# A gated attention block and a ternary feed-forward block without tile operations on GpSimd, with the group scale less the magnitude formed in PSUM

## The chip, the cores and the metric

The kernel runs on all 8 cores of one Trainium2 chip. Each core works by itself on two of the 16 sequences; every core reads the same weights. The metric is the device time of one execution in microseconds (us), that of the slowest core.

## The reference

Input x is 16 x 256 x 256 (sequence, position, feature), float32. Two blocks follow each other, each with a residual and a layer norm:

```
t     = depthwise conv over positions, 3 taps, + conv_b
u, v  = x Wu^T + bu,  x Wv^T + bv                      (256 -> 256)
gates = sigmoid(relu(x Wg1^T + bg1) Wg2^T + bg2)       (256 -> 64 -> 256)
go    = cumsum over positions(u * gates) * (v * gates)
x     = layernorm(x + t + go Wu)

gate, up = split(x Wq_gu^T)                            (256 -> 2 x 1024)
h     = silu(gate) * up ;  hn = h / rms(h)
x     = layernorm(x + hn Wq_p^T)                       (1024 -> 256)

Wq = ternary_quant(W):   per group of 64 weights, in bf16
     scale = max(mean |w|, 1e-8);   q = clip(round(w / scale), -1, 1)
     Wq = w + (q * scale - w)
```

The weights are quantized anew in each execution, on each core: 6 tiles of 128 x 1024, c = 0 to 3 for gate and up, c = 4 and 5 for the projection.

## The kernel before

Everything is laid out with features on the partitions. A core holds two sequences (b = 0, 1), and each stage exists once for each. There is no loop at run time: each engine has a list of calls written out by hand, in which each call is one or a few instructions with waits on semaphores. An engine runs its list strictly in order, so a call that waits holds all behind it. What a list says about order is what sets the order of the work.

**Loads.** SyncE's queue brings `first` (x of sequence 0, Wg1, small vectors) and `wvT`; ScalarE's queue brings `second` (Wu, Wg2) and x of sequence 1; GpSimd's queue brings the six weight tiles `w_bf` (read as float32, cast to bf16 by the transfer), all issued at the start (L191).

**Attention part.** TensorE makes h1, the gates' inputs, u and v (float32 products, L745, L756, L762). ScalarE applies relu, tanh and biases. VectorE adds the two outer conv taps (L492, L499), forms the gated u (L506), its running sum (L512), the gated sum (L520) and the product with v (L527). TensorE then turns the conv result to token-major by a product with 4 times the identity (L788) and adds the product with Wu in the same PSUM bank (L795). VectorE takes statistics (L532, L537), ScalarE adds eps (L323), GpSimd raises to the power -0.5 (L219), VectorE makes the shift (L542), ScalarE normalizes (L312). TensorE turns the result (L808), and it is split in a high and a low float16 part (ScalarE L318, VectorE L548).

**Quantization**, for each tile c of 128 x 1024:

- magnitude `w_abs` (VectorE L449 or ScalarE L296);
- group means by a product with a 128 x 128 matrix that also spreads the mean to all 64 rows of a group (TensorE, L819, L832, 2 x 512 columns), copied out of PSUM to bf16 by ScalarE (L301, L306);
- floor of the scale (VectorE L460), scale less magnitude `w_rest` (VectorE L464), mask `w_keep` = rest < magnitude (VectorE L468);
- `w_mag` = magnitude + rest (GpSimd L201 for tiles 0 to 3, VectorE L472 for 4 and 5), `w_keep` = magnitude x mask (GpSimd L197 for tiles 0 to 3, VectorE L478 for 4 and 5);
- the sign put back, `w_q` (VectorE L483).

A bound on the hidden values' scale is made from all group means of the four gate-up tiles (L841, L580, L848, L585, L852, L366, GpSimd L207).

**Feed-forward part.** For each sequence, four pairs p: `gate_up` (TensorE L872, 16 products of 256 columns, float16 high and low part), silu (ScalarE L351), `make_h` (VectorE L560), rounding to float16 (ScalarE L356), its remainder (VectorE L567 or GpSimd L213, 4 each), squares (ScalarE L361) and their sum (VectorE L576). `down` (TensorE L892) multiplies with the projection. Then the sum of squares (L904), the root (GpSimd L223), the residual (VectorE L591), statistics, root (GpSimd L227), normalization (ScalarE L342 or VectorE L610) and the store by SyncE (L184). The first gate_up call waits for the high and low part of x1 of sequence 0, for tile 0's `w_q` and for the bound.

## Time and profile before

| what | value |
|---|---|
| median of 3 runs | 83.44 us (82.3 to 84.39) |
| the profiled execution, its own time | 82.75 us |
| its span on the slowest core (core 3), first to last instruction | 81.2 us |
| spans of the 8 cores | 77.4 to 81.2 us |
| mean granted TensorE clock of core 3 | 0.895 of full |

The profiled execution lies 0.7 us below the median of the runs and 1.55 us above its own span. The trace is of the slowest core. "Busy" counts the time in which an engine has an instruction under way; an instruction that is blocked after it has started counts as busy too.

### The profile page before, as it was taken

Reading aid. Unit: us, or ns where it says so; the run is one execution under the profiler, and the core shown is the slowest. Engines: PE = TensorE matmul, PEld = TensorE weight load, DVE = VectorE, ACT = ScalarE, POOL = GpSimd, SP = SyncE. Lnnn points to the kernel's source line nnn. Section 1 sums busy time; section 2 is a strip of 40 time slices with the busy share of each in tenths; the row PEclk is TensorE's granted clock in tenths of the full one; section 3 lists DMA queues with packets and bytes.
Section 4 is the critical chain, followed back from the end, with each engine's and each line's share of the span. In section 5 each row is a group of like instructions: output and inputs, shape, how many; then the busy total and the mean of one; then the engine's idle time right before and its main releaser. Section 6 shows DMA issues by size and latency. Waiting matters only on the chain.

```text
span 81.2 us, 1378 instructions; the slowest of 8 cores (77.4 to 81.2 us)
## 1 busy us (share of the span) xinstructions
PE 58.7 (72%) x380; PEld 45.6 (56%) x380; DVE 63.6 (78%) x116; ACT 35.5 (44%) x70; POOL 34.3 (42%) x35
## 2 busy tenths in 40 slices
PE   2903504999999429994065999999959999999200
PEld 2902100586866225782043987878848888979100
DVE  2401006699999999999999895989999999898940
ACT  0701500991954700613070330059888577933440
POOL 3980000064902963646991860041820500383640
PEclk9999999999999985799955555999999999999965
DMA  0699999971000000000000000000000000000025
GB/s 0 151 249 225 168 120 150 176 136 18 0 4 0 8 0 0 0 0 0 0 4 0 0 0 0 8 0 0 0 0 0 0 0 12 0 0 0 4 89 170
DMA packets 2023, 3.43 MB, mean 42 GB/s; under 512 B 224, under 2 KB 736, under 8 KB 2016
## 3 DMA queue, kind: packets, MB, share of 16 engines
q0 software_dynamic: 864, 1.57, 13.2%
q1 hardware_dynamic: 864, 1.12, 4.9%
q10 hardware_dynamic: 288, 0.66, 3.5%
q8 instruction: 3, 0.05, 0.2%
q14 instruction: 4, 0.03, 0.1%
HBM read 4.40 MB, written 0.52 MB: 61 GB/s over the span
## 4 chain that ended last, share of the span: by engine, by line
PE 43%; DVE 16%; issue 14%; DMA 14%; ACT 8%; POOLq 1%; DVEq 0%; ACTq 0%
DMA w_bf<-wffn 14%; PE ffn_banks L872 13%; PE bank L762 7%; PE bank L892 4%; PE bank L795 4%; PE bank L788 3%; DVE w_q L483 3%; DVE shift L542 2%; PE bank L756 2%; PE ffn_banks L819 2%; PE ffn_banks L762 2%; DVE w_keep L468 2%; ACT silu L351 2%; DVE sq_sum L576 2%; ACT sq L361 2%
## 5 line engine op out<-in xcount | busy, mean ns | idle before, releaser
L201 POOL TENSOR_TENSOR w_mag<-w_abs,w_rest 128x1024 bf16<-128x1024 bf16 x4 | 8.9, 2220 | 16.4 <-DVE w_rest L464 16.4
L872 PE MATMUL ffn_banks<-x1T_hi,w_q 128*128 128x256 f16 x64 | 14.3, 272 | 1.0 <-DVE x1T_lo L548 1.0
L872 PE MATMUL ffn_banks<-x1T_lo,w_q 128*128 128x256 f16 x64 | 14.3, 272 | 0.0
L213 POOL TENSOR_TENSOR hT_lo<-hT,hT_hi 128x512 f16<-128x512 f32 x4 | 5.0, 1245 | 12.3 <-ACT hT_hi L356 12.3
L197 POOL TENSOR_TENSOR w_keep<-w_mag,w_keep 128x1024 bf16<-128x1024 bf16 x4 | 9.4, 2340 | 1.8 <-DVE w_keep L468 1.8
L468 DVE TENSOR_TENSOR w_keep<-w_rest,w_abs 128x1024 bf16<-128x1024 bf16 x6 | 9.7, 1619 | 0.0
L795 PE MATMUL bank<-second_sb,goT 128*128 128x256 f32 x16 | 6.8, 591 | 2.5 <-DVE goT L527 2.5
L301 ACT ACTIVATE w_scale<-ffn_banks 128x1024 bf16<-128x1024 f32 x4 | 4.1, 1024 | 9.6 <-PE ffn_banks L819 9.6
L351 ACT ACTIVATE silu<-ffn_banks 128x512 f32<-128x512 f32 x8 | 4.7, 590 | 7.6 <-PE ffn_banks L872 7.6
L872 PEld LDWEIGHTS ffn_banks<-x1T_hi,w_q 128*128 128x128 bf16 x64 | 6.3, 98 | 2.3 <-issue 1.5
L892 PE MATMUL bank<-w_q,hT_hi 128*128 128x256 bf16 x32 | 7.4, 272 | 0.0
L892 PE MATMUL bank<-w_q,hT_lo 128*128 128x256 bf16 x32 | 7.4, 272 | 0.0
L795 PEld LDWEIGHTS bank<-second_sb,goT 128*128 128x128 f32 x16 | 4.9, 316 | 4.1 <-issue 3.1
L872 PEld LDWEIGHTS ffn_banks<-x1T_lo,w_q 128*128 128x128 bf16 x64 | 6.3, 98 | 0.8
L819 PE MATMUL ffn_banks<-w_abs,group_mean 128*128 128x512 bf16 x8 | 3.3, 500 | 4.0 <-DVE w_abs L449 4.0
L483 DVE SCALAR_TENSOR_TENSOR w_q<-w_bf,w_keep 128x512 uint32<-128x512 uint32 x6 | 6.1, 1013 | 0.0
L560 DVE SCALAR_TENSOR_TENSOR hT<-ffn_banks,alpha,silu 128x512 f32<-128x512 f32 x8 | 6.0, 745 | 0.1
L449 DVE TENSOR_SCALAR w_abs<-w_bf 128x1024 uint16<-128x1024 uint16 x4 | 1.7, 419 | 5.2 <-DMA w_bf<-wffn 5.2
L361 ACT ACTIVATE sq<-hT 128x512 f32<-128x512 f32 x8 | 5.0, 625 | 0.9 <-DVE hT L560 0.9
L219 POOL TENSOR_TENSOR rstd<-veps,minus_half 128x2 f32<-128x2 f32 x2 | 2.2, 1096 | 7.4 <-ACT veps L323 7.4
L356 ACT ACTIVATE hT_hi<-hT 128x512 f16<-128x512 f32 x8 | 5.0, 621 | 0.6 <-DVE hT L560 0.6
L464 DVE TENSOR_TENSOR w_rest<-w_scale,w_abs 128x1024 bf16<-128x1024 bf16 x6 | 5.0, 837 | 0.0
(110 smaller groups left out, 130.4 us busy)
## 6 DMA issues: line engine op xcount, KB each, us to landing
w_bf<-wffn POOLq DMA_DIRECT2D x6, 256.0 KB, 12.8
out<-out_tok SPq DMA_DIRECT2D x4, 128.0 KB, 1.8
second_sb<-second ACTq DMA_DIRECT2D x1, 384.0 KB, 6.6
first_sb<-first SPq DMA_DIRECT2D x1, 327.5 KB, 6.1
xT_second<-x ACTq DMA_DIRECT2D x1, 256.0 KB, 8.3
wvT_sb<-wvT SPq DMA_DIRECT2D x1, 256.0 KB, 7.9
```

What stands on the lines that cost most here:

```text
L197: nc.gpsimd.tensor_tensor(w_keep[:, c], w_mag[:, c], w_keep[:, c], ALU.mult).then_inc(w_kept_made[c], 1)
L201: nc.gpsimd.tensor_tensor(w_mag[:, c], w_abs[:, c], w_rest[:, c], ALU.add).then_inc(w_mag_made[c], 1)
L213: nc.gpsimd.tensor_tensor(hT_lo[:, b, p], halves(hT[:, g % RING]), hT_hi[:, b, p], ALU.subtract).then_inc(h_lo[g], 1)
L351: nc.scalar.activation(silu[:, g % RING], ffn_banks[:, g % 2, 0], ACT.Silu).then_inc(silu_made, 1)
L361: nc.scalar.activation(sq[:, b, p], hT[:, g % RING], ACT.Square).then_inc(sq_made[g], 1)
L468: nc.vector.tensor_tensor(w_keep[:, c], w_rest[:, c], w_abs[:, c], ALU.is_lt).then_inc(w_mask_made, 1)
L483: nc.vector.scalar_tensor_tensor(w_q[:, c].bitcast(U32), w_bf[:, c].bitcast(U32), 0x80008000, w_keep[:, c].bitcast(U32), ALU.bitwise_and, ...
L560: nc.vector.scalar_tensor_tensor(hT[:, g % RING], ffn_banks[:, g % 2, 1], alpha[:, 0:1], silu[:, g % RING], ALU.mult, ALU.mult).then_inc(h ...
L762: last = nc.tensor.matmul(dst[:, m], w[:, k, m * P:(m + 1) * P], a[:, k], start=(k == 0), stop=(k == KD - 1))
L795: last = nc.tensor.matmul(ps_ytok[t], goT[:, b, k, t * P:(t + 1) * P], wuT[:, k], start=False, stop=(k == KR - 1))
L872: last = nc.tensor.matmul(halves(ffn_banks[:, g % 2, s])[:, kk], w[:, kd, s, kk * P:(kk + 1) * P], part[:, b, kd], start=(kd == 0 and part ...
L892: last = nc.tensor.matmul(ps_down[b][t], part[:, b, p, kk, t * P:(t + 1) * P], w[:, (p % 2) * 2 + kk], start=(p == 0 and kk == 0 and part ...
```

## The change

- Loads: all plain loads go through SyncE's queue, in the order x and Wu of feature half 0, of half 1, then Wg1, Wg2 and the small vectors, then x of sequence 1, then Wv. GpSimd issues weight tile 0, then makes three constants, then issues tiles 1 to 5.
- GpSimd keeps the loads, the constants and the small powers (128 x 1 and 128 x 2). All w_mag, w_keep and hT_lo are made by VectorE.
- Group means go to 32 rows of PSUM for each 512 columns (`group_mean` is 128 x 32), up to four side by side in one bank. ScalarE copies the bank once (4 copies in all), VectorE floors it once (4 floors in all). TensorE then spreads the scale over 128 rows and subtracts the magnitude in the same bank (`spread`, `neg_ident`: 2 products of 512 columns for each half tile, 24 in all), and ScalarE copies the result out as `w_rest` (12 copies).
- h1 and the gates' inputs are made as two 64-wide products side by side, on the two halves of the positions.
- The conv result is turned by a transpose instead of a product with 4 times the identity; the factor 4 goes into the conv weights.
- All eight PSUM banks are handed out call by call, the silu and h buffers are no longer a ring of 4, eps is added by VectorE, and each engine has a new order of calls.

```
 @block.sync
-            sp.dma_start(first[:], d_first).then_inc(first_in, 16)
-            sp.dma_start(wvT[:], d_wv).then_inc(wv_in, 16)
+            for k in range(KD):
+                sp.dma_start(xu[:, k], d_xu[k]).then_inc(xu_in[k], 16)
+            sp.dma_start(rest_in[:], d_rest).then_inc(rest_landed, 16)
+            sp.dma_start(x_second[:], d_x1).then_inc(x1_in, 16)
+            sp.dma_start(wvT[:], d_wv).then_inc(wv_in, 16)
 @block.gpsimd
-            for c in range(Q):
-                load_weights(c)
-            (identities) magnitude(0) keep(0) magnitude(1) keep(1) magnitude(2) root1(0) keep(2) magnitude(3)
-            hidden_scale() keep(3) root1(1) split_h(0,0) split_h(0,1) split_h(0,3) split_h(1,2)
+            load_weights(0)
+            pool.wait_ge(consts_dve, 4)
+            (affine_select of ident, neg_ident, spread)
+            for c in range(1, Q):
+                load_weights(c)
+            root1(0) root1(1) hidden_scale()
             root_rms(0) root_rms(1) root2 x4
 @block.scalar
-            act.dma_start(second[:], d_second).then_inc(second_in, 16)
-            act.dma_start(xT[1], d_x1).then_inc(x1_in, 16)
-            def round_scale(c): ... w_scale[:, c] <- ps_mean (128 x 1024), and round_scale_late (128 x 512)
+            def round_scales(i, bank):
+                act.wait_ge(mean_mm[i], len(SCALED[i]))
+                rows = 2 * QUAD * len(SCALED[i])
+                nc.scalar.activation(w_scale[0:rows, i], psum[0:rows, bank], ACT.Copy)
+            def rest_of(c, s, bank):
+                act.wait_ge(w_diff_mm[c], s + 1)
+                nc.scalar.activation(w_rest[:, c, s * BANK:(s + 1) * BANK], psum[:, bank], ACT.Copy)
+            bias_u(0) relu_h1(0) conv_middle(0) conv_middle(1) tanh_gates(0) bias_u(1) relu_h1(1)
+            magnitudes(1) tanh_gates(1) round_scales(0) magnitudes(3) round_scales(1) rest_of(0,0) rest_of(0,1)
+            magnitudes(5) rest_of(1,0) rest_of(1,1) round_scales(2) round_scales(3) rest_of(2,0) rest_of(2,1)
+            normalize1(0,0) normalize1(0,1) rest_of(3,0) normalize1(1,0) rest_of(3,1) round_x1(0) rest_of(5,0)
+            floor_top() normalize1(1,1) rest_of(4,0) scale_eps() rest_of(4,1) rest_of(5,1) silu_gate(0,0)
+            ...
 @block.vector
-            def rest(c): w_rest[:, c] = w_scale[:, c] - w_abs[:, c]
+            def floor_scales(i):
+                dve.wait_ge(scale_copied[i], 1)
+                nc.vector.tensor_single_scalar(w_scale[0:rows, i], w_scale[0:rows, i], SCALE_FLOOR, ALU.max)
+            magnitudes(0) add_left_tap(0) add_left_tap(1) add_right_tap(0) add_right_tap(1) gate_u(0)
+            running_sum(0) magnitudes(2) gate_sum(0) gate_u(1) times_v(0,0) running_sum(1) floor_scales(0)
+            times_v(0,1) floor_scales(1) gate_sum(1) top_of_partition() times_v(1,0) magnitudes(4) times_v(1,1)
+            mask(0) stats_y(0,0) magnitude(0) stats_y(0,1) keep(0) aggregate_y(0) stats_y(1,0) add_eps1(0)
+            give_sign(0) stats_y(1,1) mask(1) aggregate_y(1) magnitude(1) add_eps1(1) shift_y(0) keep(1)
+            floor_scales(2) mask(2) give_sign(1) floor_scales(3) shift_y(1) magnitude(2) top_of_all() keep(2)
+            mask(3) split_x1(0) magnitude(3) give_sign(2) keep(3) magnitude(4) give_sign(3) mask(5) make_h(0,0)
+            split_x1(1) mask(4) split_h(0,0) keep(4) make_h(0,1) magnitude(5) make_h(0,2) add_square(0,1) keep(5)
+            make_h(0,3) give_sign(4) split_h(0,1) make_h(1,0) split_h(0,2) make_h(1,1) give_sign(5)
+            ... split_h(1,1) split_h(0,3) split_h(1,2) split_h(1,3) add_ffn(0,1) ...
 @block.tensor
+            def group_means(c, bank):
+                for s in range(2):
+                    j = 2 * SCALED[SET[c]].index(c) + s
+                    nc.tensor.matmul(psum[j * QUAD:(j + 1) * QUAD, bank], group_mean[:],
+                                     w_abs[:, c, s * BANK:(s + 1) * BANK], tile_position=(0, j * QUAD))
+            def scale_less_magnitude(c, s, bank):
+                pe.wait_ge(scale_floored[SET[c]], 1)
+                nc.tensor.matmul(psum[:, bank], spread[0:rows, j], w_scale[0:rows, SET[c]], start=True, stop=False)
+                nc.tensor.matmul(psum[:, bank], neg_ident[:], w_abs[:, c, s * BANK:(s + 1) * BANK],
+                                 start=False, stop=True).then_inc(w_diff_mm[c], 1)
-            warm_up(24)
+            warm_up(40)
+            u_first(0) u_first(1) h1(0) gate(0) u_second() h1(1) v(0) gate(1) conv_turned(0,*) group_means(0)
+            v(1) conv_turned(1,*) group_means(1) group_means(2) all_means() scale_less_magnitude(0,*)
+            uv(0,0) scale_less_magnitude(1,0) uv(0,1) uv(1,0) uv(1,1) scale_less_magnitude(1,1)
+            group_means(4) group_means(3) group_means(5) turn_top() scale_less_magnitude(2,*) (3,*)
+            turn_x1(0) scale_less_magnitude(5,*) (4,0) spread_top() (4,1)
+            gate_up(0,0) turn_x1(1) gate_up(0,1) gate_up(0,2) gate_up(0,3) gate_up(1,0) ... gate_up(1,3)
+            down and square_sums
```

`SCALED = ((0,), (1, 2), (3,), (4, 5))` says which tiles share a bank of means; `hold_clock` (12 filler products in the middle) is gone; the order of the stores is (0,1), (0,0), (1,0), (1,1).

## Rows read from the trace of the kernel before

**Rows 1.** the page's head and its busy times (us, share of the span, instructions)

```profile
span 81.2 us, 1378 instructions; the slowest of 8 cores (77.4 to 81.2 us)
PE 58.7 (72%) x380; PEld 45.6 (56%) x380; DVE 63.6 (78%) x116; ACT 35.5 (44%) x70; POOL 34.3 (42%) x35
```

**Rows 2.** stretches: us, busy us of each engine (x instructions), PEclk, DMA share, GB/s

```profile
12.70:46.97 34.27, 26.43 (x130) 18.86 (x131) 33.31 (x46) 14.31 (x26) 18.86 (x10) 0.85 0.17 28
...
50.65:75.95 25.30, 23.88 (x213) 20.56 (x211) 23.94 (x43) 16.04 (x34) 8.23 (x8) 1.00 0.01 2
```

**Rows 3.** groups of VectorE instructions, shapes apart: busy us, mean ns of one

```profile
L468 DVE TENSOR_TENSOR w_keep<-w_rest,w_abs 128x1024 bf16<-128x1024 bf16 x6 | 9.7, 1619 | 0.0
...
L483 DVE SCALAR_TENSOR_TENSOR w_q<-w_bf,w_keep 128x512 uint32<-128x512 uint32 x6 | 6.1, 1013 | 0.0
...
L492 DVE SCALAR_TENSOR_TENSOR convT<-xT_second,first_sb,convT 128x255 f32<-128x255 f32 x2 | 2.7, 1412 | 0.0
...
L512 DVE TENSOR_TENSOR_SCAN cumT<-restart,ugT 128x512 f32<-128x512 f32 x2 | 2.4, 1213 | 0.0
...
L492 DVE SCALAR_TENSOR_TENSOR convT<-first_sb,convT 128x255 f32<-128x255 f32 x2 | 0.9, 480 | 0.0
```

**Rows 4.** VectorE and GpSimd in order of time: start us, us, engine, line

```profile
26.32 2.60 DVE L468 TENSOR_TENSOR w_keep<-w_rest,w_abs 128x1024 bf16<-128x1024 bf16 x1
...
37.80 1.21 DVE L512 TENSOR_TENSOR_SCAN cumT<-restart,ugT 128x512 f32<-128x512 f32 x1
...
38.94 2.00 DVE L542 SCALAR_TENSOR_TENSOR shift<-mom,rstd 128x2 f32<-128x2 f32 x1
...
25.94 2.43 POOL L201 TENSOR_TENSOR w_mag<-w_abs,w_rest 128x1024 bf16<-128x1024 bf16 x1 [3.41 <-DVE w_rest L464]
...
37.24 1.23 POOL L219 TENSOR_TENSOR rstd<-veps,minus_half 128x2 f32<-128x2 f32 x1 [1.91 <-ACT veps L323]
38.44 2.48 POOL L197 TENSOR_TENSOR w_keep<-w_mag,w_keep 128x1024 bf16<-128x1024 bf16 x1
```

**Rows 5.** two VectorE instructions in order of time, for their start-to-start distance

```profile
61.98 0.68 DVE L567 TENSOR_TENSOR hT_lo<-hT,hT_hi 128x512 f16<-128x512 f32 x1
62.59 0.68 DVE L478 TENSOR_TENSOR w_keep<-w_mag,w_keep 128x1024 bf16<-128x1024 bf16 x1
```

**Rows 6.** TensorE in order of time

```profile
16.23 3.70 PE L762 MATMUL bank<-first_sb,second_sb 128*128 128x256 f32 x8
19.77 0.60 PE L819 MATMUL ffn_banks<-w_abs,group_mean 128*128 128x512 bf16 x2
20.20 1.89 PE L762 MATMUL ffn_banks<-xT_second,second_sb 128*128 128x256 f32 x8
...
53.92 0.27 PE L872 MATMUL ffn_banks<-x1T_hi,w_q 128*128 128x256 f16 x1
54.03 0.27 PE L872 MATMUL ffn_banks<-x1T_lo,w_q 128*128 128x256 f16 x1
```

**Rows 7.** a stretch of 2 us after TensorE had stood still

```profile
40.00:42.00 2.00, 0.78 (x5) 0.38 (x6) 2.00 (x3) 0.96 (x3) 2.00 (x2) 0.55 0.00 0
```

**Rows 8.** loads: the page's queues and issues, and VectorE's wait for the first weights

```profile
q0 software_dynamic: 864, 1.57, 13.2%
...
q10 hardware_dynamic: 288, 0.66, 3.5%
...
w_bf<-wffn POOLq DMA_DIRECT2D x6, 256.0 KB, 12.8
...
xT_second<-x ACTq DMA_DIRECT2D x1, 256.0 KB, 8.3
...
12.72 0.43 DVE L449 TENSOR_SCALAR w_abs<-w_bf 128x1024 uint16<-128x1024 uint16 x1 [5.18 <-DMA w_bf<-wffn]
```

**Rows 9.** one ScalarE copy out of PSUM, and VectorE's last addition in order of time

```profile
L306 ACT ACTIVATE w_scale<-bank 128x512 bf16<-128x512 f32 x4 | 2.4, 592 | 1.2 <-PE bank L832 1.2
...
75.95 0.47 DVE L591 SCALAR_TENSOR_TENSOR z<-bank,rms_inv,x_tok 128x256 f32<-128x256 f32 x1
```

More of the change, by code:

```diff
@@ new lines, in _ @@
+            add_eps1(1)
+            shift_y(0)
+            keep(1)
+            floor_scales(2)
+            mask(2)
+            give_sign(1)
+            floor_scales(3)
+            shift_y(1)
+            magnitude(2)
+            top_of_all(4)
+            keep(2)
+            mask(3)
+            split_x1(0, 1)
+            magnitude(3)
+            give_sign(2)
+            keep(3)
+            magnitude(4)
+            give_sign(3)
+            mask(5)
+            make_h(0, 0, 2)
+            split_x1(1, 4)
@@ L838, in all_means @@
+            def all_means(bank):
+                for c in range(QGU):
+                    pe.wait_ge(w_abs_made[c], 1)
                 for c in range(QGU):
@@ L970, in build_program @@
+            down(1, 2, 0, 5)
+            down(1, 3, 0, 5)
+            down(1, 1, 1, 0)
+            down(1, 2, 1, 0)
+            down(1, 3, 1, 0)
     return nc
```

1064 lines of the change are left out of this document (522 added, 542 removed).

## The prediction

> **What bounds the kernel now.** I read the page's busy times first, then the stretches, then the groups of VectorE instructions, and last VectorE and GpSimd in order of time.
>
> The page gives VectorE the most busy time, 63.6 of 81.2 us, TensorE 58.7 and GpSimd 34.3 [rows 1]. The stretches say where: from the first weights to the end of VectorE's split of x1 (12.70 to 46.97), VectorE is busy 33.31 of 34.27 us and TensorE 26.43; from the first gate_up product on (50.65 to 75.95), TensorE is busy 23.88 of 25.30 us [rows 2]. So VectorE's list sets when gate_up starts, and TensorE with VectorE close behind sets the rest.
>
> Much of VectorE's time is not work. Masks (L468) of one shape take 1619 ns in the mean, but instructions of this width take 0.68 us where nothing disturbs them [rows 3, 5]. Beside GpSimd in order of time the reason is plain: the mask at 26.32 takes 2.60 us while GpSimd makes a w_mag from 25.94 to 28.37, and a shift on 128 x 2 elements starts at 38.94, takes 2.00 us and ends at 40.94, when GpSimd's w_keep ends (38.44 + 2.48 = 40.92) [rows 4]. VectorE stands blocked behind GpSimd's tile operations. In the stretch to 46.97 that is: masks 9.7 - 6 x 0.68 = 5.6 us; the four outer taps of sequence 1 4 x (1.412 - 0.48) = 3.7 (L492, and L499 alike); the first w_q, some 1.5 of the 6.1 - 6 x 0.68 = 2.0 in its group; the shift 1.85. Sum 12.6 us [rows 3, 4].
>
> **The change, part by part.**
>
> *VectorE up to x1's split.* 33.3 - 12.6 = 20.7 us of real work remain [rows 2]. Two starts of neighbours lie 0.61 us apart [rows 5], so I count 0.60 for a two-input tile operation. Out go five rests (3.0), five floors (1.7 by 0.34 each), one magnitude (0.34); in come three w_mag, three w_keep and one w_q more (4.2), four small floors (1.0), the second sequence's statistics, eps and shift, which today lie behind this point (1.3). The floors, magnitudes and small ones are estimates from their own durations less the same overlap of 0.07. Net +1.5, so 22.2 us, with 1.0 us of idle as in the stretch of today (34.27 - 33.31) 23.2.
>
> *When it starts.* Today VectorE's preparation is over at 12.72 - 5.18 = 7.54, and it waits 5.18 us for weight tile 0 [rows 8]. Now it waits for small vectors, third in the one queue, for tile 0, and for ScalarE's conv middle of sequence 0. A load is 144 packets, nine for each of 16 engines (288 for two, 864 for six); one takes 0.035 x 81.2 x 16 / 288 = 0.158 us on ScalarE's queue and 0.132 x 81.2 x 16 / 864 = 0.198 us on GpSimd's [rows 8]. The same bytes now come in 45 packets an engine instead of 36, so 0.126 us each. Today x of sequence 1 lands near 9.8 (1.5 + 8.3); four plain loads (5.7 us) leave 1.9 us of the 7.6 since 2.2 for weights, ten packets to 36. With one plain queue instead of two beside it, I give the weights twice that share: the small vectors land at 2.2 + 27 x 0.126 + 15 x 0.198 = 8.6, x of sequence 1 at 10.7. Bounds: 7.3, as `first` today, and 10.9, if weights and plain loads take turns one for one (27 x 0.324 + 2.2); x of sequence 1 then at 13.9. Tile 0 has its queue to itself while GpSimd makes constants, so it lands between 6 (nine of its packets among 16 others) and 12.7 as today; I take 9. ScalarE then does u's bias, relu and the middle taps, about 2.3 us, so VectorE's unbroken work starts at 11.0. With 23.2 us, gate_up starts at 34.2 instead of 50.65.
>
> *Scale less magnitude on TensorE.* 24 products of 512 columns. Two such took (20.20 - 19.77) = 0.43 us [rows 6], so 5.1 us more on TensorE; hold_clock goes. All TensorE work between the warm-up (40 products, to about 6) and gate_up: u and v 32 x 0.216, h1 and gates 3.4, turning 1.6, means 2.6, the bound 1.4, scale less magnitude 5.1, uv 16 x 0.216: 24.5 us, 0.216 from 1.73 us for 8 in the third of these rows [rows 6] (row of 20.20, less its last one's tail). There are 28.2 us for it (6 to 34.2), so VectorE's list hides it. If the cover goes, it costs what the work lies over 28 us.
>
> *ScalarE.* Twelve copies of 0.59 us [rows 9] in, four of 1.02 and four of 0.59 out, and four small ones in. 35.5 us today in all [rows 1], some 37 now, spread over a shorter span: 18 of the 24 us up to x1's split. It hides, if the order holds.
>
> *The clock.* TensorE runs at either of two levels: eight pieces took 3.70 us at 16.23 and 1.89 at 20.20 [rows 6], that is 1.2 and 2.4 GHz, and after a pause of 3 us the granted clock was 0.55 [rows 7]. A longer warm-up that runs into the first products, and a fuller list, should keep it up; I charge one trough of 3 us, 1.5 us. Bounds: 0, and see the first rival.
>
> *From gate_up on.* The same products: 8 x 16 x 0.109 + 16 x 4 x 0.109 = 21.0 us (0.109 between starts [rows 6]), square sums and x1's second turn 2.6: near the 23.9 busy us of today, which I take [rows 2]. Today's 1.4 us of waits I leave out. VectorE has 12 quantization operations left, x1's second split, 8 make_h, 8 split_h (four come from GpSimd) and 6 additions, 38 at 0.60 to 0.66: 21.5 us from 33.9, done at 56.4 with 1 us of idle, before TensorE (59.6). Then the last addition and what follows: 81.20 - 75.95 = 5.25 us today [rows 9]; eps by VectorE instead of ScalarE saves a handover, 0.3: 5.0.
>
> *GpSimd's small powers stay.* Two 128 x 2 powers now run amid VectorE's list. The scan at 37.80 took 1.21 us while such a power ran from 37.24 to 38.47 [rows 4]; the two scans average 1.213 us [rows 3], so the other took as long, and I charge nothing.
> The Trainium skill (SBUF — State Buffer, "SBUF: two separate sides") says that the port pair of VectorE and GpSimd is locked for a whole instruction and that the loser fully blocks; the w_keep at 38.44 agrees, the power does not. By that rule two powers of about 1.1 us could cost 2.2 us, and the time would be 68.4.
>
> Sum: 34.2 + 1.5 + 23.9 + 5.0 = 64.6 us of span. The profiled execution's own time lies 1.55 us above its span (82.75 and 81.2), so 66.2, which I round to 66.0. The median of the runs shown is 83.44, 0.7 above that execution, so the forecast is some 20% below either.
>
> **The rivals.**
>
> *A, slower: TensorE stays at 1.2 GHz ahead of gate_up.* The same 24.5 us become 49, from 6 to 55; gate_up starts at 55.0 instead of 35.7: 66.2 + 19.3 = 85.5 us. It decides against the change once 74% of this work runs at the lower level (18.1 of 24.5 us). For it: 24 products more, no fillers, the drop at 40 [rows 7], low durations at 16.23 [rows 6]. Against: the list is dense, and after today's drops the clock came back while TensorE worked.
>
> *A', half of it.* 12.2 us of the work at the lower level: 24.5 + 12.2 from 6 on, 42.8 instead of 35.7: 73.3 us.
>
> *B, the loads.* Weights and plain loads take turns one for one: x of sequence 1 at 13.9, 3.2 us later, all of VectorE's list with it: 69.4 us. For it: tile 0 waits alone and the plain loads have one queue. Against: today the weights got few turns.
> The Trainium skill (DMA: Bandwidth & Descriptors, "Queues, rings and completion order") states that each engine goes round between the queues that have work, a packet at a time; that is this rival. The trace bears it out in part, with ten packets to 36 on two queues.
>
> *C, the gain isn't there.* VectorE stays blocked though GpSimd has only small powers; then its list keeps the 12.6 us: 78.8 us. Against: the shift that ended with GpSimd's w_keep [rows 4].
>
> **How the numbers follow.** Forecast 0.60, A 0.04, A' 0.15, B 0.17, C 0.04. 66.0 us is the likeliest. The forecast's own range reaches from 61.5 (no trough, vectors at 7.3, x1 early, no waits) to 68.5; up to 73.5 it takes in B and A'. Outside lie A, C and some of both edges, under 0.2. Faster by over 2% (about what a measurement of this kernel can tell from no change) is all but A and part of what I have not thought of: 0.94; within 2% 0.02; slower 0.04.
>
> **What would show each step.** VectorE's masks at 0.68 us throughout; busy near 57 us in all; GpSimd with no tile operation; the first gate_up product at 33 to 37 us; TensorE nearly unbroken from there for 24 us; gate_up's 256-column products 0.109 us apart. Wrong would be: u or uv pieces at 0.45 us for long (A), the middle taps later than 12 (B), VectorE waiting for w_rest while ScalarE is late with its copies (an order that does not fit).

## The result, and the profile after

The changed kernel takes 71.47 us (median of 9 runs, 70.28 to 76.84), the kernel before 82.96 us (10 runs) beside it: ratio 0.8515, 95% interval 0.8451 to 0.8578. The forecast was 66.0 us in a range from 61.5 to 73.5. The profiled execution took 70.28 us, with a span of 68.7 us, 1.6 us less; against the forecast of 66.2 for such an execution 4.1 us are missing. A ratio with an interval is taken over undisturbed executions alone, those without one half of the chip at a lower clock and a longer time, so 0.8515 is not 71.47/82.96, which is 0.861.

The page of the kernel after, its head, busy times and granted clock, which answer to [rows 1]:

```profile
span 68.7 us, 1494 instructions; the slowest of 8 cores (66.0 to 68.7 us)
PE 54.1 (79%) x414; PEld 42.0 (61%) x416; DVE 51.5 (75%) x127; ACT 37.3 (54%) x74; POOL 13.8 (20%) x22
...
PEclk9999999999999999996589999999999999999955
```

VectorE is down from 63.6 to 51.5 busy us although it now has 127 instructions for 116, GpSimd from 34.3 to 13.8. Groups of VectorE instructions by form, which answer to [rows 3]:

```profile
L404 DVE TENSOR_TENSOR w_keep<-w_rest,w_abs 128x1024 bf16<-128x1024 bf16 x6 | 4.1, 689 | 0.5 <-ACT w_rest L241 0.3
L416 DVE SCALAR_TENSOR_TENSOR w_q<-w_bf,w_keep 128x512 uint32<-128x512 uint32 x6 | 4.1, 682 | 0.0
...
L451 DVE TENSOR_TENSOR_SCAN cumT<-restart,ugT 128x512 f32<-128x512 f32 x2 | 2.4, 1220 | 0.1
...
L433 DVE SCALAR_TENSOR_TENSOR convT<-xT_second,conv_by,convT 128x255 f32<-128x255 f32 x2 | 0.9, 481 | 0.1
```

The mask is at 689 ns for 1619, `w_q` at 682 for 1013, the taps of sequence 1 at 481 for 1412. None of these groups is stretched any more.

The stretches from the first tap to the first gate_up product, and from there to the end of TensorE's work, on the slowest core (6) and on core 4 (columns as in [rows 2]):

```profile
12.34:36.34 24.00, 21.79 (x139) 13.66 (x140) 22.90 (x53) 15.98 (x31) 2.15 (x2) 0.93 0.23 38
36.34:61.00 24.66, 23.70 (x213) 20.77 (x211) 22.43 (x40) 16.09 (x34) 4.82 (x3) 1.00 0.01 2
```

```profile
11.27:34.13 22.86, 20.79 (x140) 12.99 (x140) 21.97 (x52) 16.19 (x32) 2.46 (x3) 1.00 0.30 48
34.13:58.30 24.17, 23.49 (x212) 20.77 (x212) 23.15 (x40) 15.85 (x34) 4.49 (x3) 1.00 0.01 2
```

gate_up starts at 36.34 where it started at 50.65 [rows 2]. VectorE is busy 21.97 of 22.86 us on core 4; seven cores have this 22.86 us. On core 6 alone it is 24.00, and its mean clock is 0.93.

Not all of the 14.3 us were VectorE's. In the kernel before, its split of x1 ended at 46.97, and gate_up began 3.7 us later, behind work of TensorE for sequence 1. On seven cores of the changed kernel gate_up follows the split within 0.28 us. The two rows of before, and one of after from core 4, in order of time:

```profile
46.28 0.69 DVE L548 TENSOR_TENSOR x1T_lo<-bank,x1T_hi 128x512 f16<-128x512 f32 x1 [0.22 <-ACT x1T_hi L318]
...
47.41 3.40 PE L795 MATMUL bank<-second_sb,goT 128*128 128x256 f32 x8
```

```profile
34.13 0.27 PE L786 MATMUL banks<-x1T_hi,w_q 128*128 128x256 f16 x1 [0.28 <-DVE x1T_lo L488]
```

What came just before gate_up on core 6, TensorE in order of time, and two stretches of 2 us:

```profile
31.01 0.37 PE L754 MATMUL banks<-w_scale,spread 64*128 64x512 bf16 x1 [1.29 <-DVE w_scale L399]
31.31 0.61 PE L755 MATMUL banks<-w_abs,neg_ident 128*128 128x512 bf16 x1
```

```profile
32.00:34.00 2.00, 2.00 (x7) 1.16 (x7) 1.94 (x7) 1.70 (x4) 0.00 (x0) 0.50 0.00 0
34.00:36.00 2.00, 1.96 (x8) 0.90 (x8) 1.84 (x4) 1.15 (x2) 0.00 (x0) 0.81 0.00 0
```

TensorE waited 1.29 us for VectorE to floor tile 3's scale (all eight cores do), then core 6 ran at 0.50 of the full clock, 1.2 GHz, to about 34.7.

The tail, VectorE and GpSimd in order of time, answering to the last of [rows 9]:

```profile
55.74 2.49 DVE L498 TENSOR_TENSOR hT_lo<-hT,hT_hi 128x512 f16<-128x512 f32 x4
58.97 0.88 DVE L513 SCALAR_TENSOR_TENSOR z<-banks,rms_inv,x_tok 128x256 f32<-128x256 f32 x2 [0.73 <-POOL rms_inv L196]
...
62.45 0.48 DVE L513 SCALAR_TENSOR_TENSOR z<-banks,rms_inv,x_tok 128x256 f32<-128x256 f32 x1
63.55 0.16 DVE L531 SCALAR_TENSOR_TENSOR shift<-mom,rstd 128x1 f32<-128x1 f32 x1 [0.61 <-POOL rstd L200]
```

```profile
55.71 3.74 POOL L196 TENSOR_TENSOR rms_inv<-rms_base,minus_half 128x2 f32<-128x2 f32 x2 [18.16 <-ACT rms_base L307]
62.38 1.06 POOL L200 TENSOR_TENSOR rstd<-veps,minus_half 128x1 f32<-128x1 f32 x2 [2.93 <-DVE veps L526]
```

TensorE ends at 60.93, but the last addition starts only at 62.45, and 6.25 us follow it: 7.8 us from TensorE's end to the span's, for which the forecast had 5.0. VectorE's 0.61 us before the shift is a wait for two roots (GpSimd's `x2`), though it needs one. And the start, VectorE in order of time, answering to the last of [rows 8]:

```profile
10.06 0.17 DVE L557 TENSOR_SCALAR bg_half<-rest_sb 128x2 f32<-128x2 f32 x1 [5.80 <-DMA rest_sb<-gate_and_small]
...
12.34 0.88 DVE L433 SCALAR_TENSOR_TENSOR convT<-xu_sb,conv_by,convT 128x255 f32<-128x255 f32 x2 [1.30 <-ACT convT L277]
```

The queues of core 6 from 0 to 10 us (packets, MB, share of 16 engines; q1 is the plain queue, q0 that of the weights), and the page's issue of x of sequence 1, which was issued at 2.4 us:

```profile
q1 hardware_dynamic: 691, 1.21, 45.4%
q0 software_dynamic: 191, 0.36, 28.2%
...
xT_second<-x SPq DMA_DIRECT2D x1, 256.0 KB, 8.0
```

So the open questions were: which part of the change carries the 11.5 us, and what the 4.1 us are that the forecast lacked (the start, the clock and the tail are its candidates).

### The profile page after: what moved, and what is told of

It is laid out like the page before. It is cut to its first block, busy times and chain, and to the rows that moved or that the text cites. A ratio compares the mean times of both kernels' runs of the same rounds, so it can differ in the third digit from the quotient of the medians.

```text
span 68.7 us, 1494 instructions; the slowest of 8 cores (66.0 to 68.7 us)
## 1 busy us (share of the span) xinstructions
PE 54.1 (79%) x414; PEld 42.0 (61%) x416; DVE 51.5 (75%) x127; ACT 37.3 (54%) x74; POOL 13.8 (20%) x22
## 4 chain that ended last, share of the span: by engine, by line
PE 38%; issue 17%; DVE 16%; DMA 12%; ACT 6%; POOL 3%; SPq 1%; POOLq 1%; DVEq 1%; ACTq 0%
DMA rest_sb<-gate_and_small 12%; PE banks L684 8%; PE banks L798 7%; PE banks L728 5%; DVE hT L493 5%; PE banks L754 4%; PE banks L755 4%; DVE sq_sum L508 3%; DVE hT_lo L498 2%; PE banks L714 2%; ACT w_rest L241 2%; POOL alpha L188 2%; POOL rstd L200 2%; DVE w_q L416 2%; PE banks L722 1%
## 5 line engine op out<-in xcount | busy, mean ns | idle before, releaser
L786 PE MATMUL banks<-x1T_hi,w_q 128*128 128x256 f16 x64 | 14.1, 273 | 0.0
L786 PE MATMUL banks<-x1T_lo,w_q 128*128 128x256 f16 x64 | 14.1, 272 | 0.0
L241 ACT ACTIVATE w_rest<-banks 128x512 bf16<-128x512 f32 x12 | 6.9, 594 | 4.5 <-PE banks L755 3.3
L798 PE MATMUL banks<-w_q,hT_hi 128*128 128x256 bf16 x32 | 7.2, 272 | 0.7 <-DVE hT_lo L498 0.7
L798 PE MATMUL banks<-w_q,hT_lo 128*128 128x256 bf16 x32 | 7.2, 272 | 0.0
L786 PEld LDWEIGHTS banks<-x1T_lo,w_q 128*128 128x128 bf16 x64 | 6.3, 98 | 0.8
L786 PEld LDWEIGHTS banks<-x1T_hi,w_q 128*128 128x128 bf16 x64 | 6.3, 98 | 0.8
L493 DVE SCALAR_TENSOR_TENSOR hT<-banks,alpha,silu 128x512 f32<-128x512 f32 x8 | 5.9, 742 | 0.0
L498 DVE TENSOR_TENSOR hT_lo<-hT,hT_hi 128x512 f16<-128x512 f32 x8 | 5.2, 680 | 0.0
L755 PE MATMUL banks<-w_abs,neg_ident 128*128 128x512 bf16 x11 | 4.9, 445 | 0.2 <-issue 0.2
## 6 DMA issues: line engine op xcount, KB each, us to landing
w_bf<-wffn POOLq DMA_DIRECT2D x6, 256.0 KB, 10.8
```

The source lines that it names most:

```text
L241: nc.scalar.activation(w_rest[:, c, s * BANK:(s + 1) * BANK], psum[:, bank], ACT.Copy).then_inc(w_rest_made[c], 1)
L493: nc.vector.scalar_tensor_tensor(hT[:, b, p], psum[:, bank], alpha[:, 0:1], silu[:, p], ALU.mult, ALU.mult).then_inc(h_made[b], 1)
L498: nc.vector.tensor_tensor(hT_lo[:, b, p], halves(hT[:, b, p]), hT_hi[:, b, p], ALU.subtract).then_inc(h_lo[b], 1)
L755: nc.tensor.matmul(psum[:, bank], neg_ident[:], w_abs[:, c, s * BANK:(s + 1) * BANK], start=False, stop=True).then_inc(w_diff_mm[c], 1)
L786: last = nc.tensor.matmul(halves(psum[:, (gate_bank, up_bank)[s]])[:, kk], w[:, kd, s, kk * P:(kk + 1) * P], part[:, b, kd], start=(kd == ...
L798: last = nc.tensor.matmul(psum[:, bank, 0:D], part[:, b, p, kk, t * P:(t + 1) * P], w[:, (p % 2) * 2 + kk], start=(p == 0 and kk == 0 and ...
```

## The experiments

Times are medians of all executions; "before" is the kernel before, run beside each group of kernels on its chip (81.2 to 82.0 us in them, 82.96 beside the changed kernel). So I compare across groups by the ratio of medians, which is 0.861 for the changed kernel. Where the runs gave a ratio with an interval, it is compared with the 0.8515. The new orders as a whole, the two halves of h1 and the transposes were not tested by themselves.

**e1: GpSimd makes `w_mag` and `w_keep` of tiles 0 to 3 again, all else as after** (the four `hT_lo` stay with VectorE).

```diff
-            nc.vector.tensor_tensor(w_mag[:, c], w_abs[:, c], w_rest[:, c], ALU.add)    # c = 0..3
+            nc.gpsimd.tensor_tensor(w_mag[:, c], w_abs[:, c], w_rest[:, c], ALU.add)
-            nc.vector.tensor_tensor(w_keep[:, c], w_mag[:, c], w_keep[:, c], ALU.mult)
+            nc.gpsimd.tensor_tensor(w_keep[:, c], w_mag[:, c], w_keep[:, c], ALU.mult)
```

> The kernel after with one part undone: w_mag and w_keep of tiles 0 to 3 are again made by GpSimd (8 tile operations), everything else as after. Theory (VectorE stood blocked behind GpSimd's tile operations): VectorE loses 8 x 0.60 = 4.8 us of its own work, but its two-input instructions beside GpSimd's 2.1 to 2.5 us operations grow from 0.68 us to as much as 2.6, 8 to 12 us in all before gate_up, and signs wait for GpSimd; time 76 to 80 us. Rival (the gain came from the new orders, the load order and TensorE's part): VectorE has less to do and the time stays within 1 us of the kernel after, 70 to 72 us.

80.93 us (79.31 to 81.43) beside 81.99 of before, 0.987: all but 1 us of the gain is gone, slightly more than the theory gave. VectorE and GpSimd in order of time on the slowest core:

```profile
31.39 2.27 DVE L420 TENSOR_TENSOR w_keep<-w_rest,w_abs 128x1024 bf16<-128x1024 bf16 x1
...
33.91 2.02 DVE L495 TENSOR_SCALAR veps<-mom 128x2 f32<-128x2 f32 x1
...
38.09 2.00 DVE L499 SCALAR_TENSOR_TENSOR shift<-mom,rstd 128x2 f32<-128x2 f32 x1 [0.48 <-POOL rstd L192]
```

```profile
30.99 2.12 POOL L205 TENSOR_TENSOR w_mag<-w_abs,w_rest 128x1024 bf16<-128x1024 bf16 x1
33.80 2.11 POOL L209 TENSOR_TENSOR w_keep<-w_mag,w_keep 128x1024 bf16<-128x1024 bf16 x1 [0.69 <-DVE w_keep L420]
...
37.95 2.11 POOL L205 TENSOR_TENSOR w_mag<-w_abs,w_rest 128x1024 bf16<-128x1024 bf16 x1
```

Adding eps to 128 x 2 numbers takes 2.02 us and ends at 35.93, as GpSimd's `w_keep` does (33.80 + 2.11 = 35.91). The same operation with nothing beside it takes 0.15. Two things come on top of this. VectorE waits 4.3 us in all for GpSimd's `w_keep` before it can give signs, and TensorE waits 5.4 us at one place for the floor of tile 3's scale. Between 31 and 36 us all eight cores fall to 1.2 GHz, and gate_up starts at 41.4 to 43.9 us. On four cores of the eight the clock had not fallen at the start too: there it is 30.0 us from the first tap to gate_up instead of 22.86, and from there to TensorE's end 26.5 to 26.9 instead of 24.1. So 7.2 us of the loss lie ahead of gate_up and some 2.5 behind it.

**e2 and e8: the kernel before with GpSimd's tile operations on VectorE, nothing else.**

```diff
         # in GpSimd's list
-            magnitude(0)
-            keep(0)
...
-            split_h(1, 2)
         # in VectorE's list, each behind what it needs
+            magnitude(0)
...
+            keep(0)
...
+            split_h(1, 2)
```

> The kernel before with one part of the change alone: all w_mag, w_keep and hT_lo on VectorE, called in its list where their inputs are ready; loads, TensorE's list and all else as before. Theory: 12.6 us of blocking go, 8 x 0.60 = 4.8 us of work come ahead of gate_up, so gate_up starts some 7 us earlier; after it VectorE has four splits more (2.4 us) with some 1.7 us of blocking gone; time 75 to 78 us, that is half of the change's gain. Rival (the part matters only with the new orders): within 1 us of before.

> The kernel of e2_before_without_gpsimd_tiles once more, for an undisturbed profile: 78.8 to 79.9 us again. Theory for why moving GpSimd's tiles to VectorE alone gave only 2 us: VectorE takes over 12 operations of 0.6 us (7.2 us) and 4 splits, so it is busy without pause and gate_up still begins after 43 us, now by VectorE's own sum, with no operation over 1.2 us there. Rival: something other than VectorE is late (ScalarE's copies, the loads), and VectorE shows over 4 us of waits between 13 us and gate_up.

e2: 79.6 us (four executions, the profiled one of 138.0 us, which is not read, the others 78.8 to 79.9), ratio 0.9789 (0.9645 to 0.9934). e8, the same kernel once more: 78.89 us, one execution. So this part alone gives some 2 us, less than the 4 to 7 expected of it. Where the rest went is in e8's profile, core 4, a stretch and VectorE in order of time:

```profile
50.00:60.00 10.00, 8.59 (x54) 6.64 (x55) 4.98 (x9) 2.69 (x6) 0.00 (x0) 0.66 0.00 1
```

```profile
56.83 0.75 DVE L548 SCALAR_TENSOR_TENSOR hT<-ffn_banks,alpha,silu 128x512 f32<-128x512 f32 x1 [4.08 <-ACT silu L339]
```

```profile
PE bank L892 <- DVE hT_lo L555: 3.6, 1, 3.6
```

On this core gate_up starts at 39.69, where it was 47.79 before: 8.1 us won, by VectorE, as forecast. But from there to TensorE's end it takes 30.3 us instead of 25.1 (27.3 to 30.4 on the eight cores). The old order has a `down` product wait for a remainder that VectorE now reaches late (TensorE waits 3.6 us, the last fence, in the view of waits). TensorE's clock then falls (0.66 in the mean over 10 us), silu comes late, and VectorE stands still for 4.08 us. On this core 5.1 of 8.1 us are given back in the next stage. My expectation for e8, gate_up after 43 us with VectorE full, was wrong; the wait sits behind gate_up's start and not ahead of it.

**e7: scale less magnitude back on VectorE, all else as after.**

```diff
-            scale_less_magnitude(c, s, bank)          # TensorE, 24 products; narrow averages
+            floor(c)                                  # VectorE, w_scale 128x1024 max 1e-8
+            rest(c)                                   # VectorE, w_rest = w_scale - w_abs
```

> The changed kernel without its second part: scale less magnitude is formed on VectorE again (a full-size floor of 128x1024 and a subtraction per tile, from a scale that TensorE has averaged into all 128 rows with one product per half), and TensorE makes neither the narrow averages nor the 24 products; GpSimd still has no tile operation. VectorE gets 6 floors of about 0.34 and 6 subtractions of 0.60 us for 4 narrow floors of 0.25: 4.6 us more work; TensorE loses 12 x 0.42 = 5 us ahead of gate_up. Theory: VectorE's unbroken work sets the start of gate_up, so gate_up begins 3.5 to 5 us later (38 to 40 us), and the time is 3.5 to 4.7 us above the changed kernel's: 75 to 76 us, ratio 0.90 to 0.92. Rival: TensorE's part ahead of gate_up is what counts and VectorE has slack; time within 1 us of the changed kernel's 71.5, ratio 0.85 to 0.87.

75.15 us beside 81.16: 3.7 us above the changed kernel's 71.47, and 0.926 for 0.861 by the ratios, which is 5.3 us. The theory's range in us holds; the ratio lies just above its 0.92. The view of stretches on core 0 (one of three whose clock did not also fall at 11 us), from the first tap to gate_up, from there to TensorE's end, and six us around the start of gate_up:

```profile
10.82:37.10 26.28, 17.77 (x116) 11.91 (x115) 24.89 (x56) 14.82 (x30) 2.76 (x3) 0.89 0.27 41
37.10:62.94 25.84, 25.75 (x212) 22.15 (x212) 24.90 (x44) 15.41 (x31) 3.74 (x2) 0.91 0.01 2
```

```profile
32.00:38.00 6.00, 3.30 (x12) 1.43 (x10) 5.35 (x12) 4.41 (x10) 1.02 (x1) 0.50 0.00 0
```

Ahead of gate_up it is 26.28 us for 22.86, 3.4 more, of which VectorE's own work is 2.9 (24.89 for 21.97). From there to TensorE's end it is 25.84 for 24.14, 1.7 more, and that was not foreseen: with fewer products TensorE is busy only 17.77 of 26.28 us and waits once for 3.2 us. All eight cores fall to 1.2 GHz between 29 and 33 us, this one until 41.8, so that the first gate_up products are slow; of the changed kernel's eight cores, one fell. The two parts, 5.1 us, are near the 5.3 of the ratios. So the 24 products, which rival A charged with bringing the low clock, did the reverse: they took work from VectorE and left TensorE no long pause.

**e3: waits by place in the order.** In the changed kernel, sequence 0's second half is handled first, but its steps wait for a count of t + 1.

```diff
+        def nth(b, t):
+            return (TT - t) if b == 0 else t + 1
-                dve.wait_ge(down_mm[b], t + 1)
+                dve.wait_ge(down_mm[b], nth(b, t))        # and so in the tail's other waits
```

> The kernel after with one edit in the last stage: sequence 0's tokens are handled in the order t = 1, t = 0, but the waits ask for t + 1 events, so the first of them waits for both. Here each wait asks for as many events as its place in the order. In the trace of the kernel after VectorE idles 0.61 us for the second power at 63.55. Theory (this wait is on the chain that ends last): 0.5 to 0.8 us faster than the kernel after. Rival (the last sequence's own products and statistics set the end): no change, under 0.2 us.

69.6 us (68.16 to 70.08), ratio 0.8386 (0.8275 to 0.8498), 1.5% below the changed kernel's, though the intervals overlap. By the medians the gain is 1 us, somewhat more than the 0.5 to 0.8 expected. The tail shows it without doubt. From TensorE's end to the span's end it is now 5.3 to 6.4 us on the eight cores, for 7.7 to 8.1 in the changed kernel. So 1.5 to 2 us of the 2.8 us by which the tail was larger than forecast are waits for the wrong count.

What is left shows on cores 4 to 7, whose clock is full from gate_up to TensorE's end (on cores 0 to 3 it stands at 0.81 from about 45 to 56 us, and TensorE takes 25.0 us or more there instead of 24.14). TensorE ends at 58.00 on core 4, and VectorE in order of time:

```profile
56.03 0.88 DVE L516 SCALAR_TENSOR_TENSOR z<-banks,rms_inv,x_tok 128x256 f32<-128x256 f32 x2 [0.73 <-POOL rms_inv L199]
...
58.82 0.48 DVE L516 SCALAR_TENSOR_TENSOR z<-banks,rms_inv,x_tok 128x256 f32<-128x256 f32 x1
```

The last addition is still 0.82 us late. VectorE had waited 0.73 us for GpSimd's root of the mean square and is busy without a pause from there on. What follows the last addition is 5.03 us, as forecast.

That root took 1.04 us in the kernel before (the second one 0.69), and e3 shows by chance when it is slow. GpSimd and VectorE in order of time on core 0, then GpSimd on core 4:

```profile
54.64 0.88 POOL L199 TENSOR_TENSOR rms_inv<-rms_base,minus_half 128x2 f32<-128x2 f32 x1 [18.71 <-ACT rms_base L310]
...
54.28 2.49 DVE L501 TENSOR_TENSOR hT_lo<-hT,hT_hi 128x512 f16<-128x512 f32 x4
57.36 0.92 DVE L516 SCALAR_TENSOR_TENSOR z<-banks,rms_inv,x_tok 128x256 f32<-128x256 f32 x2 [0.59 <-PE banks L801]
```

```profile
52.78 3.73 POOL L199 TENSOR_TENSOR rms_inv<-rms_base,minus_half 128x2 f32<-128x2 f32 x2 [18.16 <-ACT rms_base L310]
```

A run of four splits of h (two inputs from SBUF each, 2.49 us) stands beside the root in both. Where the root started 0.36 us into it, it took 0.88 us; where it started together with it (VectorE's run began at 52.81 on core 4), 3.08 (the 3.73 hold the second root's 0.68 too), and it ended 0.56 us behind the last split. In the changed kernel all eight cores have the second case. The Trainium skill (SBUF — State Buffer, "SBUF: two separate sides") has a VectorE operation with two inputs from SBUF and a GpSimd operation that reads it exclude each other for a whole instruction. The 3.08 us agree with that, the 0.88 us beside the same splits do not. What the slow root costs is not measured: on core 0, with the fast root, the addition waited 0.59 us all the same, but for TensorE's `down`, which the clock of 0.81 had made late. On the cores at full clock `down` was done when VectorE's splits were, so the slow root's 0.73 us go into the time there nearly whole; that is an estimate, as no run has a fast root at full clock in this order.

**e4: the gate weights with small vectors, and x of sequence 1, on ScalarE's queue.**

```diff
-            sp.dma_start(rest_in[:], d_rest).then_inc(rest_landed, 16)
-            sp.dma_start(x_second[:], d_x1).then_inc(x1_in, 16)
+            act.dma_start(rest_in[:], d_rest).then_inc(rest_landed, 16)
+            act.dma_start(x_second[:], d_x1).then_inc(x1_in, 16)
```

> The kernel after with one part undone: the small vectors with the gate weights, and x of sequence 1, go through ScalarE's queue, x with Wu and Wv stay on SyncE's. Theory B (one plain queue gets fewer turns beside the weights, and the small vectors stand third in it): they land near 7.3 instead of 9.95 us, VectorE's unbroken work starts 1.5 to 2.5 us earlier, time 1 to 2 us less. Rival (the engines move the same bytes, the first need is x and Wu, or tile 0 that lands near 9.8): small vectors earlier but tile 0 or u later, time within 0.5 us of the kernel after.

70.41 us (68.91 to 72.13) beside 81.99, 0.859 for the changed kernel's 0.861, within the 0.5 us of the rival. The vectors land at 4.6 us on core 4 instead of 8.9 (4.3 to 7.3 on the eight cores instead of 8.9 to 10.3), and VectorE waits for the next thing, here in order of time on core 4:

```profile
10.07 0.43 DVE L393 TENSOR_SCALAR w_abs<-w_bf 128x1024 uint16<-128x1024 uint16 x1 [4.96 <-DMA w_bf<-wffn]
```

Tile 0 lands at 10.0, for 8.6 on this core of the changed kernel, and the taps start at 10.5 to 12.5 (11.3 to 12.7 in the changed kernel). Putting one load forward moves the wait to another, and makes that one later. The four cores of e4 at full clock have spans of 65.1 to 66.8 us (mean 66.0), the changed kernel's seven without a fall 66.0 to 67.3 (mean 66.7); so the second queue may be worth some 0.7 us, which the medians do not tell.

**e5 and e6: the floor of tile 3's scale earlier, and later.** On e3; in e5 ScalarE's squaring of alpha moves back as well.

```diff
             aggregate_y(1)
+            floor_scales(2)          # e5: here
             magnitude(1)
...
             keep(1)
-            floor_scales(2)
             mask(2)
+            floor_scales(2)          # e6: here
```

> On top of the waits by place (e3_tail_counts), two moves in hand-written orders: VectorE floors the scale of tile 3 before the magnitude of tile 1, not after its keep (about 1.3 us earlier), and ScalarE squares alpha after the first square of h, not ahead of the last two copies of tiles 4 and 5. Theory: on all eight cores of the changed kernel TensorE stood still 1.3 us for that floor, and on the cores whose granted clock then fell (one of eight there, four of eight in e3_tail_counts) gate_up began 1.1 to 1.9 us later after the taps than on the others (24.0 to 24.5 instead of 22.9 us). Without the pause no core falls to the low clock before gate_up, gate_up begins 22.3 to 22.9 us after the taps on every core, VectorE's 1.3 us wait for the copy of tile 4 is under 0.5 us, and the slowest core is 1.5 to 2.5 us faster than in e3_tail_counts: ratio to the kernel before about 0.815 (69.6 us became 67.5 to 68). Rival: the fall has nothing to do with this pause; it comes on some cores as before, and the time stays within 0.5 us of e3_tail_counts.

> e3_tail_counts with the floor of tile 3's scale put the other way, behind the mask of tile 2: TensorE's pause of 1.3 us becomes about 1.9 us. Theory (the pause brings the fall of the clock): the granted clock falls to its lower level between 30 and 36 us on more than four cores, up to all eight, and gate_up begins over 24 us after the taps there. Rival (no connection): the share of cores with the fall stays at one to four of eight, and gate_up moves by the 0.6 us at most.

e5: 68.17 us beside 81.16 (0.840); e6: 70.74 us. In e5 the pause of 1.3 us is gone (at most 0.3 is left of it), as is VectorE's 1.3 us wait for the copy of tile 4, and no core has a low clock between 30 us and gate_up. But the time gained little over e3 (0.840 for 0.849), for the fall came at another place, on four cores. TensorE in order of time on core 1 and on core 0:

```profile
9.60 0.66 PE L708 MATMUL banks<-xu_sb,rest_sb 128*64 128x128 f32 x8 [2.47 <-DMA rest_sb<-gate_and_small]
...
11.61 3.57 PE L687 MATMUL banks<-xT_second,xu_sb 128*128 128x256 f32 x8
```

```profile
9.65 0.66 PE L708 MATMUL banks<-xu_sb,rest_sb 128*64 128x128 f32 x8 [1.46 <-DMA rest_sb<-gate_and_small]
...
11.60 1.99 PE L687 MATMUL banks<-xT_second,xu_sb 128*128 128x256 f32 x8
```

The same eight products take 3.57 and 1.99 us. Six kernels have this start (the changed kernel, e1, e3, e5, e6, e7). In them the clock fell at 11 to 12 us on 18 of 48 cores, and TensorE had stood still there for 1.9 to 3.0 us; on the 30 others for at most 2.4 us. In e5 a fall here costs 1.6 us ahead of gate_up (24.5 instead of 22.86 after the taps).

e6 decided little: with a pause of 2.2 us (not 1.9) three of eight cores fell, between 31 and 35 us, where the theory wanted over four and the rival one to four. Taken together the runs say more. With the pause of 1.3 us (the changed kernel, e3, e4) 5 of 24 cores fell between 30 and 35 us; with 2.2 us 3 of 8; without it (e5, e9, e10, e11, e12) 0 of 40; with 5.4 us (e1) and with 3.2 us (e7) 8 of 8 each. So the pause brings this fall; what decides on which core it comes is open.

**e9, e11, e12: the early pauses.** e9 is e5 with e4's queues; e11 is e5 with 28 products of zeros in the pause; e12 is e9 with such products in three places.

```diff
-            warm_up(40, 0)
+            warm_up(48, 0)           # e12
             u_first(0, 0)
+            warm_up(16, 2)           # e12
             u_first(1, 0)
+            warm_up(28, 2)           # e11 alone
             h1_products(0, 2)
+            warm_up(10, 3)           # e12
             gate_products(0, 3, 4)
```

> e5_floor_and_eps_earlier with the two loads on ScalarE's queue of e4_two_plain_queues. The gate weights and small vectors land at about 4.6 us instead of 10, so TensorE no longer stands still 2.1 to 3 us for them, which is what the four cores with a clock fallen at 11 to 15 us had in common in e5 (there gate_up began 24.5 us after the taps instead of 22.85). Theory: neither fall is left on any core, gate_up begins 33.3 to 35.3 us (22.9 after taps at 10.5 to 12.4, which still wait for tile 0), all spans are 63.5 to 66 us and the time is 66 to 67.2 us, ratio about 0.81. Rival: the time is set by when tile 0 and the later tiles land, on the shared DMA engines, and by falls to 0.81 of the full clock that e4 showed at 16 to 21 us; time 67.5 to 68.5 as in e5.

> e5_floor_and_eps_earlier with 28 more products of zeros behind u's products, in TensorE's pause for the gate weights (1.5 us of work, 0.06 us each; they write a bank that h1 overwrites). Loads stay in one queue. Theory: the pause is 0 to 1.5 us instead of 1.5 to 3, the clock falls on no core at 11 to 15 us (four of eight in e5), gate_up begins 22.85 us after the taps on every core, the slowest core has a span of 64.5 to 65.5 us and the time is 66.3 to 67.2 us. Rival: the fall is not brought by the pause; some cores fall as before and the time stays at 68.2 us.

> e9_moves_and_queues, the best so far, with more products of zeros on TensorE in its early pauses: 48 and not 40 ahead of u, 16 between u's two halves (their inputs land 0.5 to 1.2 us apart there) and 10 ahead of the gate products (0.6 to 0.75 us wait for h1). One core of eight in e9 fell to the low clock from 8.9 to 15.7 us and had a gate_up start 3.2 us later than the other cores (37.3 instead of 33.0 to 34.7), and so the whole span of 67.1 us. Theory: with the pauses filled no core falls, all spans are 63 to 64.7 us and the time is 65.3 to 66.3 us, ratio 0.80 to 0.81. Rival: the falls come on some core in most executions whatever fills the pauses, as in e11 (one of eight); the median stays at 67 to 68 us.

e9: 67.15 us, ratio 0.8204 (0.8058 to 0.8351). Seven of eight cores have spans of 62.9 to 64.5 us; core 1 has 67.1, and its clock had fallen at 8.7 us, after pauses of 0.47 and 1.20 us for x. e11: 68.05 us, ratio 0.8374 (0.8269 to 0.8478): one core of eight fell at 11.3 us, after a pause of 1.2 us, and set the time, so the median stayed. There the theory held for seven cores and failed for the metric. e12: 66.66 us, ratio 0.8177 (0.8135 to 0.8219), in its profile with no fall on any core ahead of TensorE's end. Spans and mean clocks of its cores:

```profile
core 0: 63.5 us, clock 0.993
core 1: 64.6 us, clock 0.991
...
core 6: 64.8 us, clock 0.975
core 7: 64.5 us, clock 0.977
```

This has the lowest median, and its interval lies clear below the changed kernel's; it overlaps e9's, so the fillers' own share is not shown. One of its six executions took 72.8 us, with mean clocks of 0.83 and 0.84 on cores 4 and 5 and 0.97 or more on the others: the fillers do not exclude every fall. The median is above the 65.3 to 66.3 that I gave; the taps still start at 10.8 to 12.3 only.

**e10: the taps ahead of tile 0.**

```diff
-            magnitudes(0)
             add_left_tap(0)
...
             add_right_tap(1)
+            magnitudes(0)
```

ScalarE makes the middle taps ahead of u's bias, and VectorE takes both taps of sequence 0 first. On e9.

> e9 with one more change of order: VectorE makes all four conv taps ahead of the magnitude of tile 0, and ScalarE the middle taps ahead of the bias of u, since in e4 both engines stood still for about 5 us (4.9 to 10.1 us) with x, its copy and the small vectors in. 3.4 us of taps then lie in front of tile 0's landing, not behind it. Theory: VectorE's unbroken work ahead of gate_up is 3.4 us shorter behind tile 0, held back in part by the gates (tanh at about 11 us): gate_up begins 2 to 3 us earlier than in e9, at 31 to 33 us, and the time falls by 2 to 3 us to 63.5 to 65 us, ratio 0.78 to 0.80. Rival: the next tiles' loads (10.2 us each from issue to landing, all in by about 17 us) or the gates and ScalarE take VectorE's place as the late one; VectorE then shows 2 to 3 us of new waits between 10 and 25 us and the time is within 0.7 us of e9.

68.48 us, ratio 0.8425 (0.8324 to 0.8526): no gain, rather a loss against e9, whose interval it just overlaps. VectorE in order of time, core 0:

```profile
9.46 0.88 DVE L442 SCALAR_TENSOR_TENSOR convT<-xu_sb,conv_by,convT 128x255 f32<-128x255 f32 x2 [2.98 <-ACT convT L281]
...
18.21 0.69 DVE L455 SCALAR_TENSOR_TENSOR ugT<-gateT,uT 128x512 f32<-128x512 f32 x1 [1.93 <-ACT gateT L266]
```

The taps begin 2 us earlier, but VectorE then waits 1.9 to 2.1 us (3.6 on one core) for the gates of sequence 1, which come through ScalarE, TensorE and ScalarE again. The list ahead of them is one chain over three engines, and VectorE's share of it was not the late one there. gate_up starts at 34.3 to 37.0 us, not at 31 to 33.

## Why the prediction was right or wrong

**VectorE was the bound, and GpSimd's tile operations stretched it: right.** Masks 0.69 us throughout, GpSimd without a tile operation, and e1 brings back all but 1 us of the loss. (VectorE is busy 51.5 us in all and not near 57, a figure that the forecast does not work out.) From the first tap to gate_up the forecast had 22.2 + 1.0 = 23.2 us; seven cores of eight have 22.86. That the work in this span came out within 0.4 us in the sum is what made the size of the gain right. One part has no term in the forecast: it let gate_up follow VectorE's split at once, without saying what would take away the 3.7 us of TensorE's work that lay between them in the kernel before. TensorE's new order did, all but 0.28 us of it (1.0 on core 6).

**The start, 11.0: mis-sized.** The small vectors landed at 10.0 on the slowest core, not at 8.6. That is near the upper bound of 10.9, but not for the reason of that bound. By 10 us a DMA engine had moved 12 packets of the weights (191 / 16), fewer than the 15 of the forecast, and 43 of the plain queue (691 / 16), where the forecast had 27, those of the first three loads. The packets of the fourth and fifth load went ahead of the third one's last. With the forecast's own durations the measured counts give 2.2 + 43 x 0.126 + 12 x 0.198 = 10.0. Tile 0, which I had at 9, was in by 10.6. The taps began at 12.34 on this core, 1.3 us late.

**The clock, one trough of 1.5 us: right in size where it falls.** Core 6 lost 1.1 us by it, and the other seven nothing. I had it as a constant; it is a draw on each of eight cores, of which the metric takes the slowest. It came only where TensorE had paused, and e5, e9 and e12 show that the pauses can be removed.

**gate_up at 35.7 with the trough: 36.34.** The three terms above are all of it: start +1.3, work -0.3, clock -0.4.

**From gate_up on, 23.9 us: 24.6.** TensorE is busy 23.70 of it and VectorE ends its last split 2.7 us ahead of it. This step held. (The operations that the forecast lists for VectorE here are 35 and not 38; its 21.5 us go with 35. VectorE is busy 22.43.)

**The tail, 5.0 us: the step that failed.** It was 7.8. The forecast took the last addition at TensorE's end and 5.25 less 0.3 behind it. It started 1.5 us late, with 6.25 us behind it. The new order handles half 1 of sequence 0 first and waits for a count that only the second half fulfils, so that two additions, two statistics and two roots pile up behind TensorE; e3 takes 1.5 to 2 us back. At full clock it brings what follows the last addition to 5.03 us, the forecast's 5.0, and leaves the addition 0.82 us late. I had read the diff's new order as an order and not compared it with what each wait counts.

**The small powers, charged at nothing: right ahead of gate_up, wrong in the tail.** They stretched nothing on VectorE (the scan took 1.22 us again), but beside VectorE's splits the first root of the mean square went from 1.04 to 3.08 us. VectorE waited 0.73 us for it, and by the estimate in e3 this is most of the 0.82 us by which the last addition is still late in e3 at full clock. I had looked at who blocks VectorE, not at whom it blocks.

**The rivals.** A and A' did not come, and e7 turns A round: without the 24 products the clock is worse. (A's "74%" does not follow from its terms: 18.1 us more of TensorE's work would give 79.1 us; for the 82.75 of before it takes 21.8 of the 24.5 us, 89%.) B did not come either: x of sequence 1 landed at 10.4, near the forecast's 10.7, and not at 13.9, and the weights got 12 packets to 43. C was excluded by the masks.

The sum, by its own terms, against the forecast's span of 64.6: start +1.3, work ahead of gate_up -0.3, clock -0.4, gate_up to TensorE's end +0.7, tail +2.8, in all 4.1, which is 68.7. The start and the tail make it up. That the result lies in the stated range is in part luck: the forecast's own range ended at 68.5 us, and the part above it was there for A' and B, neither of which came.

**The parts of the change.** They don't add up. By the ratios and 82 us for before, GpSimd's tiles back cost 10.3 us and `rest` back on VectorE 5.3, together more than the 11.5 gained; GpSimd's tiles off the kernel before gave 2.4. The removal pays in full only with an order that has the next stage's operands ready, and with TensorE busy enough to keep its clock.

## What to carry to other kernels

When a diff reorders work, write beside every wait what its semaphore counts at that place; an order by hand with waits by index is a wait for both. Follow a gain into the next stage: e8 won 8 us ahead of gate_up and lost 5 behind it to one operand that its order made late. Ask of an engine that shares work with another both whom it holds up and who holds it up. On several cores with one metric, a pause of TensorE is a risk on each core, and removing it pays in the slowest one, so a change must be judged by the core rows and not by the median core.
